# A state-space stack in turns: another order of gating, centring, projections, softplus, first feeds and two copies

## What was changed

On TensorE the centring of the next turn is split: the product that reads z goes ahead of the last sums of the turn before, and the products with the gated output (`add_out`) come behind the start of y. `add_up(u, 0)` goes ahead of the convolution, and the projections x and dt go ahead of `add_up(u, 3)`. On ScalarE softplus goes ahead of the last group of decays and of the logarithm for the gate; the two copies are parted, delta's staying where it was and du's going behind the skip product. On VectorE the gating product (`make_sz`) goes from behind scan 1 to ahead of the first feeds, the first feeds wait for the product in PSUM and no longer for its copy, the close goes ahead of feed 1, and `make_u` ahead of feed 3.

```diff
--- before.py
+++ after.py
@@ -859,11 +859,17 @@
                 else:
                     if n == AFTER[1]:
                         pe.wait_ge(normed.sem, normed.at(LAST[0]))
-                    pe.wait_ge(gated.sem, gated.at(n - 2))
                     mm(head[:, 0], C.center[:], z[:, seq(b)], start=True, stop=False)
+                    return
+                ins.then_inc(centered.sem, centered.step(n))
+
+            def add_out(n):
+                b = n % 2
+                pe.wait_ge(gated.sem, gated.at(n - 2))
+                if n == 2:
                     pe.wait_ge(prepared.sem, prepared.at("center"))
-                    for h in range(H):
-                        ins = mm(head[:, 0], out_c[:, n // 2 - 1, h, :], gate[:, b, h, :], start=False, stop=h == H - 1)
+                for h in range(H):
+                    ins = mm(head[:, 0], out_c[:, n // 2 - 1, h, :], gate[:, b, h, :], start=False, stop=h == H - 1)
                 ins.then_inc(centered.sem, centered.step(n))
 
             def variance(n):
@@ -919,33 +925,33 @@
             project_dt(0)
             for u in TURNS:
                 more = u + 1 in TURNS
+                center(u + 1)
                 if u:
-                    add_up(u - 1, 6)
                     add_up(u - 1, 7)
-                center(u + 1)
+                begin_y(u)
+                if u:
+                    add_out(u + 1)
                 variance(u + 1)
-                begin_y(u)
+                add_up(u, 0)
                 if more:
                     convolve(u + 1)
-                add_up(u, 0)
-                if more:
                     project_z(u + 1)
                 else:
                     center(LAST[0])
                     variance(LAST[0])
                 add_up(u, 1)
                 add_up(u, 2)
-                add_up(u, 3)
                 if more:
                     project_x(u + 1)
                     project_dt(u + 1)
-                add_up(u, 4)
-                add_up(u, 5)
-            add_up(TURNS[-1], 6)
+                for j in (3, 4, 5, 6):
+                    add_up(u, j)
+            center(AFTER[1])
             add_up(TURNS[-1], 7)
-            for n in (AFTER[1], LAST[1]):
-                center(n)
-                variance(n)
+            add_out(AFTER[1])
+            variance(AFTER[1])
+            center(LAST[1])
+            variance(LAST[1])
 
         @block.scalar
         def _(act):
@@ -999,10 +1005,14 @@
                 act.wait_ge(mag_exped.sem, mag_exped.at(u))
                 activation(mag[:], mag[:], ACT.Ln, bias=C.one[:]).then_inc(mag_logged.sem, mag_logged.step(u))
 
-            def copies(u):
+            def copy_delta(u):
                 act.wait_ge(du_made.sem, du_made.at(u))
+                activation(delta[:, u % 2], head, ACT.Copy).then_inc(delta_copied.sem, delta_copied.step(u))
+
+            def copy_du(u):
+
+                act.wait_ge(fed.sem, fed.at((u, 0, 1)))
                 activation(du[:, u % 2], du_ps, ACT.Copy).then_inc(du_copied.sem, du_copied.step(u))
-                activation(delta[:, u % 2], head, ACT.Copy).then_inc(delta_copied.sem, delta_copied.step(u))
 
             def skips(u):
                 for h in range(H):
@@ -1033,13 +1043,14 @@
             copy_low(0)
             log_z(0)
             softplus(0)
-            copies(0)
+            copy_delta(0)
             act.wait_ge(prepared.sem, prepared.at("decay"))
             decays(0, 0)
             sigmoid_z(0)
             skips(0)
             for u in TURNS:
                 more = u + 1 in TURNS
+                copy_du(u)
                 decays(u, 1)
                 decays(u, 2)
                 square(u + 1)
@@ -1057,11 +1068,11 @@
                 decays(u, 6)
                 if more:
                     copy_low(u + 1)
+                    softplus(u + 1)
                 decays(u, 7)
                 if more:
                     log_z(u + 1)
-                    softplus(u + 1)
-                    copies(u + 1)
+                    copy_delta(u + 1)
                     decays(u + 1, 0)
                     sigmoid_z(u + 1)
                     skips(u + 1)
@@ -1092,7 +1103,10 @@
 
             def feed(u, q, s):
                 dve.wait_ge(b_in[q], 16 * (u + 1))
-                dve.wait_ge(du_copied.sem, du_copied.at(u))
+                if q:
+                    dve.wait_ge(du_copied.sem, du_copied.at(u))
+                else:
+                    dve.wait_ge(du_made.sem, du_made.at(u))
                 if q >= 2:
                     dve.wait_ge(scanned.sem, scanned.at((u, 2 * q - 3)))
                 elif u:
@@ -1163,32 +1177,33 @@
             prepared_by(ins, "center")
             make_u(0)
             make_du(0)
+            make_sz(0)
             feed(0, 0, 0)
             feed(0, 0, 1)
             for u in TURNS:
                 more = u + 1 in TURNS
                 scan(u, 0)
-                feed(u, 1, 0)
                 if u:
                     close(u - 1)
+                feed(u, 1, 0)
                 scan(u, 1)
-                make_sz(u)
                 scale(u + 1)
                 scan(u, 2)
                 feed(u, 2, 0)
                 scan(u, 3)
                 scan(u, 4)
-                feed(u, 3, 0)
                 if more:
                     make_u(u + 1)
                 else:
                     scale(LAST[0])
+                feed(u, 3, 0)
                 scan(u, 5)
                 scan(u, 6)
                 if more:
                     make_du(u + 1)
                 scan(u, 7)
                 if more:
+                    make_sz(u + 1)
                     feed(u + 1, 0, 0)
                     feed(u + 1, 0, 1)
             close(TURNS[-1])
```

## What the kernel has to compute

```python
def _mamba(x, in_w, cw, cb, xpw, dtw, dtb, A_log, Dp, ow):
    B, L, _ = x.shape
    xz = x @ in_w
    u, z = jnp.split(xz, 2, axis=-1)
    up = jnp.pad(u, ((0, 0), (D_CONV - 1, 0), (0, 0)))
    uc = cb + sum((up[:, k:k + L, :] * cw[:, k] for k in range(D_CONV)))
    u = jax.nn.silu(uc)
    proj = u @ xpw
    dt = proj[..., :DT_RANK]
    Bm = proj[..., DT_RANK:DT_RANK + D_STATE]
    Cm = proj[..., DT_RANK + D_STATE:]
    delta = jax.nn.softplus(dt @ dtw + dtb)
    A = -jnp.exp(A_log)

    def step(h, inp):
        d_t, b_t, c_t, u_t = inp
        dA = jnp.exp(d_t[..., None] * A)
        h = dA * h + (d_t * u_t)[..., None] * b_t[:, None, :]
        y = jnp.einsum('bdn,bn->bd', h, c_t)
        return (h, y)
    ...
    y = jnp.moveaxis(ys, 0, 1) + u * Dp
    y = y * jax.nn.silu(z)
    return y @ ow
for i in range(in_proj_w.shape[0]):
    y = _mamba(x, in_proj_w[i], ...)
    x = _layer_norm(y + x, ln_w[i], ln_b[i])
```

## The kernel as it stood

| what | before |
|---|---|
| median of 3 runs (lowest to highest) | 787.8 us (786.22 to 790.23) |
| the profiled execution's own time; its span on the slowest core | 795.33 us; 793.5 us |
| spans of the 8 cores | 777.6 to 793.5 us |
| busy: TensorE (PE) | 568.8 us, 72% |
| busy: VectorE (DVE) | 537.3 us, 68% |
| busy: ScalarE (ACT) | 392.4 us, 49% |
| busy: GpSimd (POOL) | 369.3 us, 47% |
| scans L1090 on VectorE (the stack's 64) | 64 in 145.1 us, 2280 ns each |
| products with C L1222 on GpSimd | 64 in 150.0 us, 2356 ns each |
| sums L911 on TensorE | 512 matmuls in 129.7 us |

### Profiler output for the unedited kernel

How to read it: one execution, slowest core, us unless ns; L and a number is a source line. 1 busy time by engine, 2 the same in 40 slices (tenths; PEclk the granted TensorE clock), 3 DMA queues, 4 the chain that set the end, 5 groups by cost and what they waited for, 6 DMA issues and landing times. The chain is left out here.

```text
span 793.5 us, 8607 instructions; the slowest of 8 cores (777.6 to 793.5 us)
## 1 busy us (share of the span) xinstructions
PE 568.8 (72%) x2609; PEld 389.9 (49%) x2609; DVE 537.3 (68%) x847; ACT 392.4 (49%) x999; POOL 369.3 (47%) x217
## 2 busy tenths in 40 slices
PE   3036017999758789973967878678787769789886
PEld 2035005456534247841746656466565534564464
DVE  4899852356556947665788888889877729546753
ACT  4530005256326424226657656676565338737743
POOL 0565001044111810043867778778786829406730
PEclk8559558578857579985979879999797989999999
DMA  3986000000003200006144160532505000000000
GB/s 85 275 247 217 3 1 0 1 2 2 1 14 78 109 1 0 1 1 214 37 178 146 68 213 2 212 125 89 214 4 210 1 0 1 0 2 0 1 1 14
DMA packets 24396, 54.97 MB, mean 69 GB/s; under 512 B 8704, under 2 KB 11550, under 8 KB 23838
## 3 DMA queue, kind: packets, MB, share of 16 engines
q1 hardware_dynamic: 23342, 54.26, 21.0%
q10 hardware_dynamic: 1008, 0.17, 0.1%
HBM read 53.78 MB, written 0.56 MB: 68 GB/s over the span
## 5 line engine op out<-in xcount | busy, mean ns | idle before, releaser
L1222 POOL TENSOR_TENSOR m_hs<-m_hs,m_c_ring 128x1024 f32<-128x1024 f32 x64 | 150.0, 2356 | 60.8 <-DVE m_hs L1090 60.6
L911 PE MATMUL m_bank<-m_hs,w_c_ident 128*128 128x256 f32 x512 | 129.7, 410 | 28.1 <-POOL m_hs L1222 28.1
L1090 DVE TENSOR_TENSOR_SCAN m_hs<-m_bank,m_inp 128x1024 f32<-128x1024 f32 x64 | 145.1, 2280 | 3.3 <-PE m_bank L911 2.4
L911 PEld LDWEIGHTS m_bank<-m_hs,w_c_ident 128*128 128x128 f32 x512 | 103.1, 205 | 50.3 <-POOL m_hs L1222 32.8
L1022 ACT ACTIVATE m_bank<-m_delta,m_decay 128x255 f32<-128x255 f32 x256 | 106.1, 460 | 24.7 <-DVE m_hs L1090 23.9
L1214 POOL TENSOR_TENSOR m_inp<-m_b_ring,m_du 128x1024 f32<-128x1024 f32 x24 | 56.5, 2355 | 13.3 <-DMA m_b_ring<-m_rows 13.3
L1100 DVE TENSOR_TENSOR m_inp<-m_b_ring,m_bank 128x1024 f32<-128x1024 f32 x40 | 47.3, 1200 | 2.7 <-DMA m_b_ring<-m_rows 2.7
L1799 POOL TENSOR_TENSOR a_prob<-a_prob,a_rden 128x512 f32<-128x512 f32 (+1 forms) x16 | 23.5, 1466 | 44.4 <-DVE a_rden L2075 44.4
L2424 PE MATMUL p_gbank<-p_prod,w_c_ident 128*128 128x128 f32 x112 | 15.7, 307 | 38.9 <-POOL p_prod L2393 38.9
L2004 ACT ACTIVATE a_prob<-a_bank,a_nmax 128x128 f32<-128x128 f32 (+1 forms) x64 | 26.0, 419 | 27.7 <-DVE a_nmax L2071 27.7
L880 PE MATMUL m_bank<-z,m_tap_w 128*128 128x256 f32 (+3 forms) x128 | 33.1, 417 | 8.1 <-DVE z L1122 6.6
(11 more groups left out here) (427 smaller groups left out, 1395.2 us busy)
## 6 DMA issues: line engine op xcount, KB each, us to landing
m_c_ring<-m_rows SPq DMA_DIRECT2D x36, 512.0 KB, 8.1
m_b_ring<-m_rows SPq DMA_DIRECT2D x35, 512.0 KB, 7.2
w_m_tap_rows<-in_m_tap_rows SPq DMA_DIRECT2D x4, 512.0 KB
w_m_in_w<-in_m_in_w SPq DMA_DIRECT2D x5, 256.0 KB
w_c_pos<-in_c_pos SPq DMA_DIRECT2D x1, 1024.0 KB
w_moe_gate<-in_moe_gate SPq DMA_DIRECT2D x1, 1024.0 KB
w_moe_up<-in_moe_up SPq DMA_DIRECT2D x1, 1024.0 KB
w_moe_down<-in_moe_down SPq DMA_DIRECT2D x1, 1024.0 KB
```

The costliest lines, as they stand in the source:

```text
L911: ins = mm(y_ps[u % 2][:, h], C.ident[:], hs[:, q % 2, h, s, :], start=False, stop=j == STEPS[-1] and s == 3)
L1090: v.tensor_tensor_scan(flat(hs[:, q % 2, h]), flat(dA[h]), flat(inp[:, q % 2, h]), 0.0, ALU.mult, ALU.add)\
L1222: nc.gpsimd.tensor_tensor(hs[:, q % 2, h], hs[:, q % 2, h], c_ring[:, q], ALU.mult)\
```

## Timing with the edit

New time over old: 0.9623, so faster.

| what | before | after |
|---|---|---|
| median (lowest to highest), 6 runs each | 788.73 us (786.22 to 790.64) | 759.1 us (757.07 to 760.13) |
| ratio after to before, 95% interval | | 0.9623 (0.96 to 0.9647) |
| profiled execution: its time; span of its slowest core | 795.33; 793.5 us | 757.07; 755.2 us |
| seven turns, softplus's sum to softplus's sum, on the 8 cores | 230.2 to 234.2 us | 201.8 to 205.6 us |
| TensorE, VectorE, ScalarE, GpSimd busy | 568.8, 537.3, 392.4, 369.3 us | 542.8, 536.7, 393.6, 369.2 us |

A forecast was written before the change was run, and what follows sets the result against it. VectorE was taken as the bound: 27.97 us of own work plus 1.3 us of wait, 29.3 us a turn, say 29.8 against 33.6. Seven turns save 27 us, first and last turn cancel: 761 us, 752 to 773.

The forecast's parts named there:

- VectorE as the bound: Turns of the stack: VectorE sets the pace, with 27.97 us of own work in a 34.22 us turn; GpSimd, 26 us, does not bind.
- The wait for softplus: VectorE's wait for ScalarE's softplus in each turn, 2.88 us, expected to go.
- The gating product, ahead of the first feeds: VectorE before the first feeds: gating must wait for delta's copy, decays and the sigmoid, about 1.1 to 1.5 us new wait.
- The wait of 0.70 us before the close: VectorE's wait for the last sums of y, 0.70 us a turn, should go too.
- The wait for the root: VectorE's 2.67 us wait for the variance's root: near nothing at the high clock, 2 us at the low one.
- The clock's part: Wait for the root before the change: 1.06 us instead of 2.67 in a turn with more of the high clock.
- The high clock in most turns: TensorE's gap before the last sums gets shorter, so the high clock is expected in most turns.
- The turn of 31.5 us: Length of a turn of the stack at the low clock after the change, against 29.3 us at the high clock.
- The sum: Turns of say 29.8 us against about 33.6 us before; seven turns give 7 x 3.8 = 27 us.
- The first turn's head: Start of the stack: the first turn loses about 1 us.
- The last turn: End of the stack: the last turn gains about 1 us, as much as the first loses.

## Looking back

### Why the prediction was right, and where it was not

The prediction was 761 us (752 to 773); it is 759.1 us, 3.8% below the 788.7 us of before. A turn, below, goes from softplus's sum on VectorE to that of the next turn; the high clock is a granted TensorE clock of 1.00, the low one 0.50, and 0.85 or 0.94 are averages of the two over a turn.

**The main cause** is that VectorE, which has 27.7 us of work in a turn of the stack, waited 6.5 us in it before (4.2 us at the high clock) and waits 1.4 us now: turns of 29.1 us instead of 34.2 (31.8 at the high clock). Two groups of moves do it, and each was run alone. Projection, u and softplus moved early, alone: 773.8 us against 791.4 us, ratio 0.9772. All the rest without these: 777.0 us, ratio 0.9812. The gains nearly add: 2.3% and 1.9%, against 3.8% for both.

**VectorE as the bound, 27.97 us of own work a turn.** Right: VectorE is busy for 27.6 to 27.8 us in a turn, before and after.

**The wait for softplus (2.88 us) goes.** Right: 0 to 0.8 us are left. That it was a real loss and did not hide behind another is shown by the kernel of before with this part alone: undisturbed turn 29.62 us, 2.2 us under the 31.82 us of a turn at the high clock.

**The gating product, ahead of the first feeds, waits 1.1 to 1.5 us.** A little too high: 0.79 to 0.99 us, and in some turns 0.29 us before scan 7, for sum 3 that went behind the projections. What the prediction did not see is what the move is for. With gating back behind scan 1, and the start of y behind the variance, the kernel takes 768.0 us (ratio to the kernel before 0.9724), about 8 us more: the first feeds wait for the rows of B (5.5 us in all on the slowest core), and u waits for its sigmoid (12.5 us), since the start of y then stands ahead of the convolution at a low clock.

**The wait of 0.70 us before the close goes.** Right, and it was the low clock's: in the kernel before with TensorE's gap filled and nothing moved it was gone too.

**The wait for the root (2.67 us) goes because the z product of the centring is done early, and because a feed lies behind the close.** The time was right: 0 to 0.28 us in most turns, 0.81 us at most, the waits above nothing in turns with a clock of 0.94. The clock's part was right too: in the kernel before with its gap filled the wait was 1.07 us, so 1.6 of the 2.67 us go by the clock. Both reasons hold for the rest. With the z product alone put back behind the gate the wait at the high clock is 0.46 us instead of none, which the kernel's ratio (0.9614, against 0.9623 with it early) is too coarse to show; the other 0.6 us is about what VectorE's new order accounts for, with a feed of 1.2 us where the gating product of 0.67 us stood. With the close and its neighbours on TensorE in their old order as well, the wait is 1.58 us at the high clock and 2.96 us at a low one, and the kernel takes 779.7 us. The close and the norm are 4.0 to 4.5 us apart at the high clock in all these kernels, so what counts there is how much work VectorE has between the two: 4.0 us now, with the feed, and 2.9 us without it.

**The two moves on VectorE hang together.** With softplus early in all four kernels, as ratios to the kernel before: neither gating nor close moved, 0.9772 (0.9735 to 0.9809); all of the change but gating and the start of y, 0.9724 (0.9689 to 0.9759); gating with the first feeds and copies, but not the close and its neighbours, 0.9871 (0.9843 to 0.9899), slower than neither; both, 0.9623. The first two intervals overlap, so what the close brings without gating is not shown. Gating ahead alone opens a hole before the norm that the feed behind the close fills.

**The high clock in most turns.** Right: 0.94 to 1.00 instead of 0.85; the gap before the last sums is 0.3 us instead of 3.76. The turn of 31.5 us that the prediction allowed for at the low clock did not occur, the longest was 30.3 us. How much of the gain is the clock's own was measured by filling TensorE's gap in the kernel before with six idle matmuls: nearly every turn 31.82 us, ratio 0.9886 (0.983 to 0.9942), so 5 to 13 us. The Trainium skill, TensorE: Matmul & The Clock Gate, section HAM oscillation — how this bites in real kernels, describes this: a wait in every repetition throttles the clock, and each repetition starts cold. The traces agree in part: before the last sums TensorE was idle for 3.76 us and the next 8 us ran at 0.50, and with the gap filled the turn ran at 1.00; but in the very next turn the same gap of 3.76 us left the clock at 1.00, so here it was most repetitions and not each.

**The sum.** Turns of 29.8 us on average against 33.6 were forecast; on the slowest cores of the profiles it is 205.6 / 7 = 29.4 against 234.2 / 7 = 33.5, 28.6 us in seven turns instead of 27. The first turn's head, from softplus's sum to the first scan, grew on these cores from 368.44 - 361.94 = 6.5 to 362.61 - 355.21 = 7.4 us, near the 1 us forecast; over all cores it was 4.6 to 7.3 us and is 7.4 us. The last turn gained 2.9 us, where 1 was said. Gating's wait and the low clock were put too high and the last turn's gain too low; the head's loss was put too low on the four cores where it grew from 4.6 us. These misses partly cancel, and the time came out 2 us below the forecast.

### What to carry to other kernels

On the engine that sets the pace, list every wait and the work that lies between the link that starts the waited-for chain and the one that ends it; an order is good when that work is as long as the chain. Moving one operation out of such a place can cost more than its new place gains, so moves of this kind are to be tried in pairs. What seems to be idle time on the pacing engine may also be the time in which a transfer lands: taking it away can bring the transfer's wait up instead.

### What the runs showed of the hardware that was not expected

- Matmuls that compute nothing made the kernel faster: six of 256 columns in a gap of 3.8 us, and the turn went from 34.2 to 31.82 us in nearly every turn, while TensorE's busy time in it stayed at 27.3 us (27.4 before, with fewer and slower matmuls).
- The clock still decides small things in the kernel after. A core with the clock at 1.00 in turn after turn (core 2) has turns of 28.49 us; on core 1 the sums behind the variance took 3.39 us instead of 1.99 where the clock dipped to 0.70, and its turns are 29.1 us. Both cores had nearly the same gap on TensorE before it, 1.28 and 1.30 us, so the gap alone does not say where the clock falls.
- The same 32 KB store of rows took 1.5 us in one turn and 4.0 us in the next on the same core, before the ring loads could start.
- The scans did not slow down with GpSimd busier beside them: with its 64 products packed closer (idle before them 11.8 us instead of 60.6) they take 2277 ns instead of 2280. The Trainium skill, SBUF — State Buffer, section SBUF: two separate sides, says that a VectorE instruction with two inputs in SBUF and a GpSimd instruction that reads SBUF lock each other out of a shared pair of ports. The scan reads one of its two from PSUM, and so do the feeds, so the traces agree with that but do not test the lock.
